# A gated cross-attention and mixture-of-experts block: epsilon as bias of the roots, a new order of the engines' work, and the shared expert's sixth chunk as one group of matmuls

## The diff under test

The sums with epsilon go: ScalarE's square root takes it as bias, and the root of the second norm is two instructions. The second norm's `gains` are split off and made later. VectorE normalises x ahead of its first context product, and GpSimd starts its own products only when VectorE's three are done. Pair 2 is summed by GpSimd instead of VectorE, and GpSimd's list is put in another order. The first half's router matmuls, split (`stage_lo`) and choice, and the shared expert's first chunk, stand later in the lists. In the shared expert the weights are laid out so that the sixth chunk's 64 columns of gate and 64 of up are neighbours: one group of 6 matmuls with 128 weight columns takes both.

```diff
-        on_pool = (4, 6, 8, 10, 12, 14)
+        on_pool = (2, 4, 6, 8, 10, 12, 14)
...
             add_skip(0)
             add_skip(1)
+            pool.wait_ge(kv0_ready, 3)
             for hc in range(1, HC):
                 pairs(0, hc, (0, 1, 2))
                 add_skip(hc + 1)
             pool.wait_ge(skip_added, HC + 1)
+            sum_units(2)
+            sum_units(4)
             pairs(1, 0, (0, 1, 2))
-            sum_units(4)
+            sum_units(6)
             pairs(1, 1, (0, 1, 2))
-            sum_units(6)
+            sum_units(8)
             pairs(1, 2, (0, 1, 2))
-            pairs(1, 3, (0,))
-            sum_units(8)
-            pairs(1, 3, (1, 2))
+            sum_units(10)
+            pairs(1, 3, (0, 1, 2))
             low_part(0)
-            sum_units(10)
             low_part(1)
+            sum_units(12)
             low_part(2)
             low_part(3)
-            sum_units(12)
+            sum_units(14)
             count_choices(0)
-            sum_units(14)
...
             def root(g):
                 gs = slice(QB * g, QB * (g + 1))
-                act.wait_ge(ve_ready, g + 1)
-                A(sd[:, gs], ve[:, gs], ACT.Sqrt).then_inc(sd_ready, 1)
+                act.wait_ge(mv_ready, QB * (g + 1))
+                A(sd[:, gs], mv[:, gs, 1], ACT.Sqrt, bias=eps[:, 0:1]).then_inc(sd_ready, 1)
...
             def roots(g):
-                act.wait_ge(rv_ask, 2 * (g + 1))
-                A(rv_sd[:], rv_in[:], ACT.Sqrt).then_inc(rv_got, 1)
+                gs = slice(QB * g, QB * (g + 1))
+                act.wait_ge(mv2_ready, QB * (g + 1))
+                A(rv_sd[:, 1], mv2[:, gs, 1], ACT.Sqrt, bias=eps[:, 1:2], scale=1.0 + EPS_RMS).then_inc(rv_got, 1)
+                A(rv_sd[:, 0], mv2[:, gs, 1], ACT.Sqrt, bias=eps[:, 0:1]).then_inc(rv_got, 1)
...
             def out_ask(g):
...
-                    step(V.bn_aggr(mv2[:, b], stats2[:, b]))
-                settle()
-                V.tensor_scalar(rv_in[:, 0], mv2[:, gs, 1], EPS_LN, None, ALU.add).then_inc(rv_ask, 1)
-                V.tensor_scalar(rv_in[:, 1], mv2[:, gs, 1], 1.0 + EPS_RMS, EPS_LN * EPS_RMS, ALU.mult, ALU.add).then_inc(rv_ask, 1)
+                    V.bn_aggr(mv2[:, b], stats2[:, b]).then_inc(mv2_ready, 1)
...
             q_ask(0)
+            q_scales(0)
+            normalise()
             dve.wait_ge(in_ctx[0], 16)
             product(V, 0, 0, 0, kv0_ready)
-            q_scales(0)
-            normalise()
             product(V, 0, 0, 1, kv0_ready)
...
-                    if k == 5:
+                    if k == 3:
+                        gains(0)
+                    if k == 6:
                         stage_lo(0)
+                    if k == 7:
                         choose(0)
-                    if k == 7:
-                        sh_mul(0)
             units_sum(PAIRS - 1)
 
-            sh_mul(1)
+            sh_mul(0)
             add_out(2)
             out_stats(2)
             add_out(3)
             out_stats(3)
             out_ask(1)
+            sh_mul(1)
             norms(1)
+            gains(1)
...
+                if i == CH - 1:
+                    for c in range(2):
+                        for k, (w, a) in enumerate(PARTS):
+                            last = T.matmul(B_GATE[v % 2][0:2 * m], sgu[w][:, c, i * P:i * P + 2 * m], xs[a][:, c],
+                                            start=(c == 0 and k == 0), stop=(c == 1 and k == 2))
+                    last.then_inc(gate_done, 1)
+                    return
...
                     if k == 5:
                         rows_T(0)
                         rows_T(1)
+                    if k == 6:
                         logits(0)
-                    if k == 6:
-                        sh_gu(0, (0,))
-            sh_gu(0, (1,))
-
+
+            sh_gu(0)
+            sh_gu(1, (0,))
             ranks(0)
-            sh_gu(1)
             out_T(2)
             out_T(3)
+            sh_gu(1, (1,))
             sh_gu(2)
-            sh_gu(3)
+            sh_dn(0)
             rows_T(2)
             rows_T(3)
-            sh_dn(0)
+            sh_dn(1)
             logits(1)
-            sh_dn(1)
+            sh_gu(3)
+            ranks(1)
+            sh_dn(2)
             sh_gu(4, (0,))
-            ranks(1)
+            slot_rows(0)
             sh_gu(4, (1,))
-            sh_dn(2)
-            slot_rows(0)
-            sh_gu(5, (0,))
+            sh_dn(3)
             slot_rows(1)
-            sh_gu(5, (1,))
-            sh_dn(3)
+            sh_gu(5)
             sh_dn(4)
```

More of the change, by code:

```diff
@@ L7, with build @@
 ALU, ACT, AX = mybir.AluOpType, mybir.ActivationFunctionType, mybir.AxisListType
-def build(nc, x, ctx, g_xattn, g_ffn, ker, skip, w_norm, w_router, w_gu, w_down, sw_gate, sw_up,
+def build(nc, x, ctx, g_xattn, g_ffn, ker, skip, w_norm, w_router, w_gu, w_down, sw_gu,
           sw_down, w_sgate, w_norm_row, out, z_dram, y_dram):
@@ L16, in build @@
     F = w_gu.shape[-1]
-    FS = sw_gate.shape[1]
+    FS = sw_down.shape[0]
     TOPK, CAP = 4, 128
@@ L63, in build @@
         mv = sb("mv", [P, B, 2])
-        ve, sd, rq, nbq = (sb(n, [P, B]) for n in ("ve", "sd", "rq", "nbq"))
+        sd, rq, nbq = (sb(n, [P, B]) for n in ("sd", "rq", "nbq"))
+        eps = sb("eps", [P, 2])
         toep = sb("toep", [P, NHEAD, L])
@@ L69, in build @@
         mv2 = sb("mv2", [P, B, 2])
-        rv_in = sb("rv_in", [P, 2, QB])
         rv_sd = sb("rv_sd", [P, 2, QB])
@@ L90, in build @@
         w_sh = sb("w_sh", [P, B])
-        sgu = [sb(n, [P, 2, 2, FS], F32R) for n in ("sgu_hi", "sgu_lo")]
+        sgu = [sb(n, [P, 2, 2 * FS], F32R) for n in ("sgu_hi", "sgu_lo")]
         sdn = sb("sdn", [P, CH, D])
@@ L111, in build @@
         zeros = xnT[:, 0, 0:D // P].rearrange("p b t -> p (b t)")
-        sgu_raw = wgu[:].rearrange("p r n c f -> p (r n c f)")[:, 0:4 * FS].rearrange("p (n c f) -> p n c f", n=2, c=2)
+        sgu_raw = wgu[:].rearrange("p r n c f -> p (r n c f)")[:, 0:4 * FS].rearrange("p (c f) -> p c f", c=2)
         toep_flat = toep[:].rearrange("p h l -> p (h l)")
@@ L153, in build @@
             "pool_step consts tanh_ready wr_ready split_hi split_lo")
-        dve_step, ve_ready, sd_ready, rq_ready, q_ready, q_ready_dve, t_in, t_out, t_out_dve, diag_ready, skip_added = sems(
-            "dve_step ve_ready sd_ready rq_ready q_ready q_ready_dve t_in t_out t_out_dve diag_ready skip_added")
+        dve_step, mv_ready, sd_ready, rq_ready, q_ready, q_ready_dve, t_in, t_out, t_out_dve, diag_ready, skip_added = sems(
+            "dve_step mv_ready sd_ready rq_ready q_ready q_ready_dve t_in t_out t_out_dve diag_ready skip_added")
         kv_ready, kv0_ready, unit_done, unit_read, oT_ready, oT_shared, halved, oT_out, x1_ready = sems(
             "kv_ready kv0_ready unit_done unit_read oT_ready oT_shared halved oT_out x1_ready")
-        rv_ask, rv_got, norm_ready, gain_ready, z_ready, base_ready, xnT_out, xnT_ready, logits_done, arg_ready, ex_ready, half_ready = sems(
-            "rv_ask rv_got norm_ready gain_ready z_ready base_ready xnT_out xnT_ready logits_done arg_ready ex_ready half_ready")
+        mv2_ready, rv_got, norm_ready, gain_ready, z_ready, base_ready, xnT_out, xnT_ready, logits_done, arg_ready, ex_ready, half_ready = sems(
+            "mv2_ready rv_got norm_ready gain_ready z_ready base_ready xnT_out xnT_ready logits_done arg_ready ex_ready half_ready")
         chosen_ready, rank_done, tok_hot_ready, k_hot_ready, slot_hot_ready, rows_done, rows_ready, scaled = sems(
@@ L207, in _ @@
             sp.dma_start(wsg[:], w_sgate.rearrange("(p c) e -> p (c e)", c=2)).then_inc(in_small, 16)
-            sp.dma_start(sgu_raw[:, 0].rearrange("p c f -> p (c f)"), sw_gate.rearrange("(p c) f -> p (c f)", c=2)).then_inc(in_shared, 16)
-            sp.dma_start(sgu_raw[:, 1].rearrange("p c f -> p (c f)"), sw_up.rearrange("(p c) f -> p (c f)", c=2)).then_inc(in_shared, 16)
+            for c in range(2):
+                sp.dma_start(sgu_raw[:, c], sw_gu[:, c]).then_inc(in_shared, 16)
             whole = FS // P
@@ L299, in low_part @@
                 pool.wait_ge(split_hi, 1)
-                n, c = divmod(i, 2)
-                nc.gpsimd.tensor_tensor(sgu[1][:, n, c], sgu_raw[:, n, c], sgu[0][:, n, c].bitcast(F32),
+                c, n = divmod(i, 2)
+                f = slice(n * FS, (n + 1) * FS)
+                nc.gpsimd.tensor_tensor(sgu[1][:, c, f], sgu_raw[:, c, f], sgu[0][:, c, f].bitcast(F32),
                                         ALU.subtract).then_inc(split_lo, 1)
@@ L394, in _ @@
             A = nc.scalar.activation
+            act.dma_start(x_sb[:, GB:QB], x[:, GB:QB]).then_inc(in_x[1], 16)
             act.dma_start(skip_sb[:], skip).then_inc(in_skip, 16)
-            act.dma_start(x_sb[:, GB:QB], x[:, GB:QB]).then_inc(in_x[1], 16)
             bc = lambda ap, n: bass.AP(tensor=ap.tensor, offset=ap.offset, ap=[[0, P], [1, n]])
@@ L399, in _, with diagonal @@
```

(65 more changed lines are left out.)

## The computation

```python
# x, ctx: 8 x 128 x 256; heads of 8 rows; 32 experts of width 176, 4 per token; shared expert of width 704
kv = einsum('bhil,bhjl->bijhl', ctx, ctx)              # per head
out = causal_conv(kv, ssm_kernel) + kv * D
out = einsum('bijhl,bhil->bjhl', out, layernorm(x))    # eps 1e-5
x = x + tanh(g_xattn) * out
h = w_norm * rms(layernorm(x))                         # eps 1e-5, then 1e-6
probs = softmax(h @ w_router); top 4 experts of every row, at most 128 rows per expert
y = (silu(h @ w_gate[e]) * (h @ w_up[e])) @ w_down[e]  # for the chosen e
sh = silu(h @ sw_gate) * (h @ sw_up) @ sw_down         # 704 = 5 * 128 + 64
x = x + tanh(g_ffn) * (layernorm(x) + sum(w * y) + sigmoid(h @ w_shared_gate) * sh)
```

## Where the time went without the edit

| | |
|---|---|
| median of 3 runs | 216.65 us (215.63 to 218.73) |
| profiled execution: own time, span | 215.72 us, 213.4 us |
| busy over the span: PE, DVE, ACT, POOL | 87%, 56%, 38%, 59% |
| busy in 20 to 40 us: PE, DVE, POOL | 17.28, 18.94, 14.00 us |
| busy in 40 to 60 us: PE, DVE, POOL | 15.52, 17.88, 19.61 us |
| busy in 75 to 105 us: PE, DVE | 29.84, 19.49 us |
| busy in 105 to 160 us: PE, DVE, POOL | 55.00, 17.82, 42.20 us |
| second half's output transposes (L925) start | 72.25 us |
| first shared-expert matmuls of the tail (L989) start | 181.98 us |

### One profiled run, no edit

How to read it: one execution, slowest core, us unless ns; L and a number is a source line. 1 busy time by engine, 2 the same in 40 slices (tenths; PEclk the granted TensorE clock), 3 DMA queues, 4 the chain that set the end, 5 groups by cost and what they waited for, 6 DMA issues and landing times.

```text
span 213.4 us, 2959 instructions
## 1 busy us (share of the span) xinstructions
PE 185.7 (87%) x900; PEld 142.9 (67%) x900; DVE 120.0 (56%) x303; ACT 81.5 (38%) x190; POOL 125.1 (59%) x137
## 2 busy tenths in 40 slices
PE   0049779994899799999999999999999998999991
PEld 0036457672677589777777777777777775888860
DVE  1592999999675797954324233332222332038885
ACT  4270158002752556611444443444434442811110
POOL 3499908999968217137778777777777533300000
PEclk9999999999769999999999999999999999999996
DMA  4999999300099950203369999899943211199602
GB/s 127 356 391 381 293 356 383 132 5 0 7 296 318 280 216 34 69 10 112 99 193 312 306 302 311 305 313 320 297 144 99 73 42 68 47 316 348 220 0 98
DMA packets 21261, 42.57 MB, mean 199 GB/s; under 512 B 3078, under 2 KB 14283, under 8 KB 21248
## 3 DMA queue, kind: packets, MB, share of 16 engines
q1 hardware_dynamic: 17600, 34.05, 47.7%
q0 software_dynamic: 3072, 8.08, 11.9%
q10 hardware_dynamic: 576, 0.27, 0.7%
HBM read 32.22 MB, written 10.49 MB: 200 GB/s over the span
## 4 chain that ended last, share of the span: by engine, by line
PE 73%; DVE 18%; DMA 3%; ACT 2%; issue 2%; DVEq 0%; ACTq 0%
PE banks L1069 18%; PE banks L1090 13%; PE banks L989 12%; PE banks L1002 8%; PE banks L911 8%; PE banks L1057 4%; PE banks L912 3%; PE banks L1081 3%; DMA x_sb<-in_x 3%; DVE oT L623 2%; DVE prod L615 2%; DVE kv L262 2%; PE banks L942 2%; DVE x_sb L860 1%; DVE x_sb L629 1%
## 5 line engine op out<-in xcount | busy, mean ns | idle before, releaser
L350 POOL DMA_INDIRECT y_scratch<-toep,row_to x32 | 32.2, 1008 | 16.9 <-ACT toep L494 10.7
L345 POOL DMA_INDIRECT toep<-z_scratch,row_of x32 | 31.9, 996 | 15.3 <-issue 8.2
L911 PE MATMUL banks<-kv,toep 128*128 128x384 f32 x64 | 29.3, 542 | 7.0 <-DVE prod L615 5.8
L765 DVE TENSOR_TENSOR act_u<-act_g,banks 128x176 f32<-128x176 f32 x32 | 10.8, 338 | 41.0 <-ACT act_g L488 41.0
L1069 PE MATMUL banks<-wgu,xeT 128*128 128x352 f32 x80 | 27.0, 460 | 0.0
L1002 PE MATMUL banks<-sdn,sa 128*128 128x256 f32 (+1 forms) x96 | 22.7, 381 | 0.0
L262 POOL TENSOR_TENSOR kv<-ctxT 128x512 f32<-128x512 f32 x21 | 21.8, 1066 | 0.1
L1090 PE MATMUL banks<-wdn,toep 88*128 88x256 f32 x80 | 20.8, 381 | 1.0 <-DVE toep L771 1.0
L771 DVE COPY toep<-banks 88x256 f32<-88x256 f32 x32 | 13.5, 421 | 13.4 <-PE banks L1081 13.4
L989 PE MATMUL banks<-xs_hi,sgu_hi 128*128 128x512 f32 (+1 forms) x48 | 20.8, 434 | 0.0
L494 ACT ACTIVATE toep<-banks 128x256 f32<-128x256 f32 x32 | 12.3, 384 | 20.5 <-PE banks L1090 17.2
(11 more groups left out here) (122 smaller groups left out, 327.2 us busy)
## 6 DMA issues: line engine op xcount, KB each, us to landing
wgu<-in_w_gate_up SPq DMA_DIRECT2D x10, 704.0 KB
kv<-in_w_gate_up SPq DMA_DIRECT2D x6, 704.0 KB
y_scratch<-xnT SPq DMA_DIRECT2D x1, 4096.0 KB, 24.0
kv<-y_scratch SPq DMA_DIRECT2D x8, 512.0 KB, 7.4
wdn<-in_L_ffn_w_down SPq DMA_DIRECT2D x10, 352.0 KB
kv<-in_L_ffn_w_down SPq DMA_DIRECT2D x6, 352.0 KB
toep<-in_L_xattn_ssm_kernel SPq DMA_DIRECT2D x3, 512.0 KB, 8.8
z_scratch<-z SPq DMA_DIRECT2D x2, 512.0 KB, 4.8
```

The costliest lines, as they stand in the source:

```text
L345: nc.gpsimd.indirect_dma_start(xe[:, e % RX], None, z_dram, bass.IndirectOffsetOnAxis(ap=row_of[:, e:e + 1], axis=0)).then_inc(in_xe[e % R ...
L350: nc.gpsimd.indirect_dma_start(y_dram, bass.IndirectOffsetOnAxis(ap=row_to[:, e:e + 1], axis=0), ye[:, e % RY], None, bounds_check=TOPK * ...
L765: V.tensor_tensor(act_u[:, e % 2], act_g[:, e % 2], bank[e % 2][:, F:2 * F], ALU.mult).then_inc(a_ready, 1)
L911: T.matmul(o, toep[:, h, 0:P], pairs, start=True, stop=False)
```

## Forecast, written ahead of the run

VectorE paces to about 70 us, TensorE from 75 us, VectorE at the end. At most 6.3 us less 1.3, taken as 5, plus tail 0.6: 216.4 - 5.6, predicted 210.9 us, 8 in 10 between 207.5 and 215.0.

## Measured

| | before | changed |
|---|---|---|
| median | 217.28 us (10 runs, 215.63 to 218.73) | 209.41 us (10 runs, 207.71 to 211.86) |
| profiled execution: own time, span | 215.72 us, 213.4 us | 209.09 us, 207.1 us |

What follows compares the result with a forecast made beforehand.

Steps and rivals of the forecast that it cites:

- The start: Kernel start, VectorE's context products beside GpSimd's and its wait for the first pair: first pair about 1.5 us earlier.
- GpSimd held back: At the start, GpSimd's products wait for VectorE's; with normalising first, the first pair comes about 1.5 us earlier.
- The attention: Attention's second half: sums with epsilon gone (1.7 us), wait for the split gone (1.9), one sum to GpSimd (1.2).
- From the transposes to the first expert I count nothing: Output transposes to first expert: TensorE's work stays equal, a half chunk moved behind the transposes; no gain counted.
- The tail: Last chunk: six matmuls fewer are 1.4 us, but VectorE is ready only 0.63 us before; about 0.6 us arrives.
- The give-back by GpSimd: Attention: GpSimd, full there, gives back about 1.3 us, above all through shared weights' low parts late for TensorE.
- The other side that I had named: Rival: GpSimd ends the attention, VectorE's saving becomes waits, gather latency is bare; about 217 us, no separate chance given.

## Review

### Why the prediction was right, and where its sum was not

The forecast was 210.9 us, faster by 5.6 us from a base of 216.4 us; measured were 209.41 us against 217.28 us, 7.9 us less (ratio 0.9614). The direction and the range held. The terms did not, and that the sum came so near is in part luck: one term was far too small and the others together too large. The start, forecast at 1.5 us, was worth some 5 us; all the rest, forecast at 4.1 us, brought 0.5% (about 1 us, with an interval from nothing to 2 us) when it stood alone.

**The main cause is the start, and it was mis-sized.** I forecast 1.5 us for it. With the start alone put back to the old order the kernel took 214.56 us, 5.1 us more than the changed kernel, at a ratio of 0.9954 (0.9906 to 1.0001) to the kernel before, where the whole change has 0.9614 (0.9567 to 0.9661): all but half a per cent of the gain is gone with it. With the start alone added to the old kernel the ratio was 0.9795 (0.9661 to 0.9928), resting on two runs, and 0.988 between the medians. So the start is the largest part, 3.4% when it is taken away and 1.2% to 2% when it is added. The two don't agree, and the old lists seem not to carry the lead: with the start alone, 3.95 us at the first pair's matmul had become 1.25 us at VectorE's fourth pair, in part because the first matmuls of that execution stayed slow. Start and lists together bring more than each for itself, though the few runs leave room for doubt.

In the trace of the changed kernel the first pair's matmul starts at 11.45 us instead of 15.49 us. Two things make these 4.04 us. One I had not weighed at all, and the description of the change ahead doesn't name it: the load of x was moved ahead of the skip weights on ScalarE's queue. Putting these two loads back alone moved the first pair to 13.10 us, and the kernel took 212.13 us, so this swap of two lines is 1.65 us of the start. The rest, 2.35 us, is the order of the lists, which I had weighed too low: with normalising put first, VectorE is through with it and with its three products before GpSimd begins its own. In the kernel before, two normalisings took 2.14 us and two products 3.20 us beside GpSimd; now two normalisings take 1.17 us and all three products 2.41 us. ScalarE's list was reordered as well, and no run tells its share from VectorE's.

**"GpSimd held back": the right picture, but not by the wait.** I had expected a gain from keeping GpSimd's products off VectorE's. They are kept off, but not by the wait that the change adds: without that wait VectorE's products took 2.42 us instead of 2.41 us and the kernel 209.15 us. GpSimd is adding the skip till 10.66 us, having waited 0.83 us for ScalarE's diagonals, and then it is the one that loses: its three products took 3.48 us instead of 3.04 us beside the end of VectorE's last.

**Is it the clock instead?** TensorE's granted clock differs from run to run, so a rival is that the start's 5 us are a clock that fell less. The runs speak against it. The changed kernel's spans are 205.9 to 207.1 us where the mean granted clock was 0.993 to 0.996, and with the start put back the one such execution (0.994) has 211.3 us; at a mean clock of 0.982 to 0.990 it is 207.0 to 208.1 us, in two executions 209.6 and 209.9 us, against 212.1 to 213.5 us. At either clock the start costs some 4 to 6 us. For the whole change the clock does matter: the two executions of the kernel before with a mean clock of 0.992, timed beside the experiments, have spans of 211.3 and 211.5 us, and the others there, at 0.969 to 0.988, 213.4 to 216.7 us. So at the high clock the change is worth 4 to 6 us, and the rest of the 7.9 us seems to come with a clock that falls less in the changed kernel. I had not foreseen that, and no run isolates it.

**The attention: the size about right where it stands, little of it at the end.** I forecast 3.5 us for this term (5.0 less the start's 1.5). From VectorE's first to its last product of a pair the kernel before takes 47.86 us and the changed one 43.19 us, 4.67 us less. Some of that is the clock, which fell twice there in the profiled execution of the kernel before. But the 1.67 us of the sum with epsilon were not won. That operation has 4 columns, and one like it took 0.17 us while GpSimd was idle; it took 1.67 us because GpSimd's low part, begun just before it, ran till 50.32 us. In the changed kernel the small operations that follow it meet GpSimd's three products (3.04 us from 45.51 us on) instead, and take 1.03, 1.08 and 0.96 us where they had taken 0.45, 0.22 and 0.32 us. A cost of GpSimd's neighbourhood doesn't go with the instruction that happened to bear it. The Trainium skill, "SBUF — State Buffer", section "Who interferes with whom", says that VectorE and GpSimd share one pair of ports under an exclusive lock and that, for operations that need it, the one that comes second is blocked till the other's instruction ends; these rows agree: each ends within 0.1 us of the end of the GpSimd instruction beside it. What did pay, by the trace and not by a run of its own: one sum of 1.21 us less on VectorE, and the wait of 1.95 us ahead of the split of x gone, less 0.77 us, since the split itself takes 2.19 us beside GpSimd's low parts instead of 1.42 us. The choice of experts (about 2 us) was moved behind the last product and not saved: the transposes still wait for it.

**"From the transposes to the first expert I count nothing": wrong by 1.2 us.** TensorE's work there is equal (28.07 us busy before, 28.36 us now), but the stretch takes 29.41 us instead of 28.23 us. The first half of the sixth chunk used to fill the time before the row numbers; now one down product more stands ahead of them, and TensorE waits 0.7 us for VectorE and 0.3 us for the choices, where it had no such waits. The kernel with only the start put back, which has these same lists, takes 29.42 us, so this belongs to the lists.

**Not foreseen: the experts take longer.** From the first gate and up to the last down it is 82.45 us instead of 80.37 us. The two traces with the old order of lists have 80.37 and 80.38 us, the six with the new order 80.71 to 82.45 us. In the changed kernel's chain of waits GpSimd and its scatters appear in this stretch, with landings of 5.85 and 7.83 us for which ScalarE waits before it frees a bank (9.5 us of such waits in all, 3.4 us before); TensorE then waits 1.5 us for ScalarE, and had no such wait before. That is read from the traces only; no run isolates it, and why the new order brings it on stays open. It is one of three places where the attention's saving went: with everything but the start changed, the last product of a pair is 4.58 us earlier than in the kernel before, the transposes 2.50 us, the first expert 1.31 us, the last expert's down matmuls 0.16 us. In the first of these places the clock took part: 18 matmuls ahead of the transposes took 5.81 us there and 4.21 us in the changed kernel's trace.

**The tail: right, by the trace.** Six matmuls fewer are 1.4 us of TensorE, and I forecast that 0.6 us arrive, since VectorE is ready only then. With the sixth chunk in two groups again, VectorE's last two products of chunks are 4.48 us apart, and 3.89 us in the changed kernel. The time of that kernel (209.67 us) is not told apart from 209.41 us. The sixth chunk, which the change's name speaks of, is worth about 0.9 us in both places together, read from the traces alone.

**The give-back by GpSimd, 1.3 us, with the low parts as its cause: the place right, the cause wrong.** TensorE does wait 2.64 us for the last low part. With the low parts earlier this wait fell to 0.23 us, but VectorE then waited 2.46 us for GpSimd's sum and TensorE 2.73 us for the counted choices, and the kernel took 210.75 us, not less. GpSimd is full there (19.61 of 20 us busy from 40 to 60 us, before and after), so what speaks from this one other order is that the sum of its work binds and not the place of the low parts. The other side that I had named, GpSimd setting the end of the attention, did come in this sense: from 26.8 us to the shared expert's first matmul at 58.65 us the chain that ended last runs through GpSimd. It came with VectorE's list shorter still, so the time fell all the same.

### What to carry to other kernels

Look at the order of the first two loads on every queue before all else: what the first long chain needs must be issued first. Whether such a lead arrives depends on the lists behind it: in the new lists it did, in the old ones 1.3 of 3.95 us were left at the end. A small operation that takes ten times its normal time beside GpSimd is no saving when it is removed, if another small one takes its place beside GpSimd; ask what will stand there then. A run that adds a part of a change to the old kernel can give another answer than one that takes it out of the new; make both before a share is named. Where three engines are all near full, a saving on one of them shows up at the next hand-over as a wait, so follow the lead from stage to stage instead of adding up the savings.

### What the runs showed of the hardware that I had not expected

The first matmuls of the attention run at half pace although the granted clock of the profile reads 1.00 in that stretch: two passes of a 128x384 product take 1.47 to 1.62 us there and 0.81 us later. How long this lasts differs between executions. In the changed kernel the second such pair already takes 0.81 us, 4.2 us after TensorE's first instruction; in the kernel with the low parts moved, whose start is the same, it takes 1.49 us, and VectorE's first product comes at 15.61 us instead of 14.43 us:

```profile
13.26 0.81 PE L924 MATMUL banks<-kv,toep 128*128 128x384 f32 x2
```

```profile
13.44 1.49 PE L924 MATMUL banks<-kv,toep 128*128 128x384 f32 x2
```

So about 1 us of the 4.95 us by which VectorE's first product moved (4.95 less the 4.04 us of the matmul is 0.9 us) may be no merit of the change.

The fall of the granted clock after the attention is also not the same from run to run. Of twelve executions of the changed kernel, the five with a mean granted clock of 0.993 to 0.996 have spans of 205.9 to 207.1 us, five with 0.985 to 0.988 have 207.0 to 208.1 us, and two more with 0.986 and 0.987 have 209.9 and 209.6 us. So two executions of one kernel can lie a per cent apart with the clock as the difference that the records show; what set the last two apart they don't show.
